# A vision tower on one core: patch matmuls with the image tile stationary

## The chip, the cores and the metric

The kernel runs on one core of a Trainium2 chip. The metric is the device time of one execution in microseconds; of the kernel before, three runs took 1017.16 to 1019.17 us, with a median of 1018.29 us. All arithmetic that matters here is in float32. TensorE is the matrix engine (its matmuls and its loads of the stationary operand are told apart in the profile as PE and PEld), VectorE is DVE, ScalarE is ACT, GpSimd is POOL and SyncE is SP.

## The reference, cut to what matters

128 images of 3 x 224 x 224 are cut into 64 patches of 28 x 28 pixels. Each patch becomes a token of 128 values; a class token goes ahead of the 64, and all are multiplied by the position table. Then come a windowed attention with residual, and a mixture-of-experts block.

```python
patches = X.reshape(B, C, N_PATCHES, PATCH, N_PATCHES, PATCH)
patches = patches.transpose(0, 2, 4, 1, 3, 5).reshape(B, N_PATCHES * N_PATCHES, IN_D)   # IN_D = 3*28*28
tokens = jnp.einsum('bpi,hi->bph', patches, W) + b
tokens = jnp.concatenate([cls, tokens], axis=1)
h = tokens * pos_embed[None, :, :]
h = h + _L0_attn_ref(_layernorm(h, axis=-1), L0_attn_W_c)
h = h + _L0_ffn_ref(_layernorm(h, axis=-1), ...)
```

## The kernel before

The program has three stages. Stage one (to about 490 us of the span) makes the tokens, the attention, the second layer norm and the router, and scatters each token's row to its two experts' places in memory. Stage two runs the experts, stage three gathers their rows and adds the shared and the final feed-forward. The change is in stage one alone.

Stage one goes over 16 groups of 512 tokens (8 images, four tiles of 128 tokens); one more tile holds the class tokens. Each engine runs its own loop over the groups, two groups to a pass, in an order that is written out by hand; semaphores tie the loops together.

**Patches.** SyncE loads the rows of the images so that a partition holds one pixel row of one colour (84 of 128 partitions); the last 7 of the 28 pixels of a patch row are moved by VectorE (`move_block`, L868) to partitions 96 to 127. So a patch is 21 column steps `s` with up to 116 values each; partitions 84 to 95 are a gap, set to zero once at start (`zero_gap`, L361). ScalarE copies four steps at a time into `xquad` (`copy_units`, L559), two steps side by side: a step's tile then lies with every second word. The 21st step is the contiguous tile `xlast`. TensorE's `patch` (L1304) has a half group (256 tokens) in six units, five of four matmuls and a last one of one; a group is twelve units. A matmul has the weights of its step, `wp[:, s]`, stationary, and 256 tokens of the tile moving, so the sums come out with the 128 features on the partitions, in one bank, `pa`. The weights are laid out at start: VectorE zeroes `wlaid` and copies into it together with ScalarE, 21 transposes (L1301) go to banks, ScalarE copies them to `wp`.

**From patches to h.** When the twelve units are through, ScalarE takes `pa` to `hF` with the bias added (`take_patch`, L576, L578). TensorE transposes `hF` in four tiles to `t1` (L1371), and VectorE multiplies `t1` by the positions, giving `h` with tokens on the partitions (L981).

**One group on TensorE** (`body`, L1364): transposes of `hF`; patch unit 0 of the next group; transposes of the attention's output of the group before (`t_th`); units 1 and 2; transposes of `xh`; unit 3; scores; units 4 to 7; transposes of the attention weights `a_bd`; unit 8; context; transposes of `z`; unit 9; gates (the router's matmuls, L1347); units 10 and 11; the attention's output head with the ranks (L1353 to L1361) in its midst. The counts of `xact_ready` and `xunit_used` pass the units between ScalarE and TensorE.

**One group on VectorE** (`body`, L956): `h`, its statistics and variance (L936 to L954); a block move; `xh` (L945), for which GpSimd raises the variance to the power -1/2 (L771); `h2` of the group before, its statistics; then, with block moves between, softmax (L1004 to L1021), `z`, and the routing from `lg` (L1035) to the positions `posg` (L1075). The next group's `h` follows. `link` counts steps of VectorE in `dve_step`, 23 a group.

Of the kernel before, what the change touches and what calls it, by code (L numbers as in the profile page):

```python
# [24 lines left out]
ALU = mybir.AluOpType  # L25
# [3 lines left out]
P = 128  # L29
D = 128  # L30
# [35 lines left out]
N_LOADS = 18  # L66
# [11 lines left out]
V_LG, V_LB, V_FG, V_FB, V_TB = V_FB2 + 1, V_FB2 + 2, V_FB2 + 3, V_FB2 + 4, V_FB2 + 5  # L78
V_END = V_TB + 1
# [19 lines left out]
def build(nc, consts, x, tok_w, tok_b, cls_tok, pos, w_c, ln_g, ln_b, r_w, r_b, ew1, eb1, ew2, eb2,  # L99
          sw1, sb1, sw2, sb2, f_g, f_b, fw1, fb1, fw2, fb2, out):  # L100
    with ExitStack() as ctx:
# [102 lines left out]
        xT, aT, cT, hF = (fm[:, i * GTOK:(i + 1) * GTOK] for i in range(4))  # L204
# [78 lines left out]
        gap_zeroed_dve, gap_zeroed_pool = sem("gap_zeroed_dve"), sem("gap_zeroed_pool")  # L283
        wp_ready = sem("wp_ready")
        x_loaded = [[sem(f"x_loaded{k}{u}") for u in range(HALVES)] for k in range(2)]
        hF_ready, t1_done, h_ready = sem("hF_ready"), sem("t1_done"), sem("h_ready")
# [74 lines left out]
        def zero_gap(eng, g, b, done):  # L361
# [22 lines left out]
        def _(sp):  # L384
            def load_x(g, k, u):

                for b in range(u * HIMG, (u + 1) * HIMG):
                    if isinstance(g, int) and g < 2:
                        for eng_zeroed, order in ((gap_zeroed_dve, DVE_GAPS), (gap_zeroed_pool, POOL_GAPS)):
                            if (g, b) in order:  # L390
                                sp.wait_ge(eng_zeroed, order.index((g, b)) + 1)
# [135 lines left out]
        def _(act):  # L527
# [6 lines left out]
                     (vecs[V_FB:V_TB], f_b.unsqueeze(0)), (vecs[V_TB:V_END], tok_b.unsqueeze(0)),  # L534
# [86 lines left out]
            def body(g, k, h, ahead=2, nt=GT):  # L621
# [21 lines left out]
                if ahead:  # L643
                    take_patch(g + 1)
# [6 lines left out]
            copy_units(1, 1, 0, 1)  # L651
            take_patch(0)
            copy_units(1, 1, 1, 4)
# [107 lines left out]
        def _(pool):  # L761
            pool.memset(neghalf[:, :], -0.5).then_inc(neghalf_set, 1)
            pool.wait_ge(neghalf_set, 1)
            for n in range(8):
                zero_gap(pool, *POOL_GAPS[n], gap_zeroed_pool)
            pool.wait_ge(wp_t, W_TILES)
            zero_gap(pool, *POOL_GAPS[8], gap_zeroed_pool)
            pool.wait_ge(gap_zeroed_pool, len(POOL_GAPS))
# [98 lines left out]
        def _(dve):  # L867
# [7 lines left out]
            for n in range(3):  # L875
                zero_gap(dve, *DVE_GAPS[n], gap_zeroed_dve)
# [19 lines left out]
            zero_gap(dve, *DVE_GAPS[3], gap_zeroed_dve)  # L896
            zero_gap(dve, *DVE_GAPS[4], gap_zeroed_dve)
            dve.wait_ge(w_laid, CH + CH * len(BLOCKS))
            zero_gap(dve, *DVE_GAPS[5], gap_zeroed_dve)
# [3 lines left out]
            zero_gap(dve, *DVE_GAPS[6], gap_zeroed_dve)  # L903
# [52 lines left out]
            def body(r, k, h_, nt=GT, attn=True, ahead=2):  # L956
# [338 lines left out]
        def _(pe):  # L1295
# [3 lines left out]
            pe.wait_ge(w_laid, CH + CH * len(BLOCKS))  # L1299
            for s in range(MAIN):  # L1300
# [277 lines left out]
```

## Time and profile before

| | |
|---|---|
| median of three runs | 1018.29 us (1017.16 to 1019.17) |
| the profiled execution, its own time | 1019.08 us |
| its span, first to last instruction | 1017.4 us |
| mean granted TensorE clock | 0.959 |
| busy: PE, PEld, DVE | 902.2 us (89%), 746.0 us (73%), 669.0 us (66%) |
| busy: ACT, POOL | 580.8 us (57%), 452.0 us (44%) |

The busy time of an engine is the time in which at least one of its instructions ran. Matmuls overlap in the pipeline, so a matmul's duration is longer than the time from one start to the next; the pace of a row of matmuls is read from the start of the row to the start of what follows it. A float32 matmul appears as two records, each with its own weight load; a float32 transpose is one. In a chain of waits each piece is followed back to what released it. "Idle before" in brackets is the time that the engine stood still ahead of an instruction, with what ended it.

### The profile page before, as it was taken

Reading aid. Unit: us, or ns where it says so; the run is one execution under the profiler, and the core shown is the slowest. Engines: PE = TensorE matmul, PEld = TensorE weight load, DVE = VectorE, ACT = ScalarE, POOL = GpSimd, SP = SyncE. Lnnn points to the kernel's source line nnn. Section 1 sums busy time; section 2 is a strip of 40 time slices with the busy share of each in tenths; the row PEclk is TensorE's granted clock in tenths of the full one; section 3 lists DMA queues with packets and bytes.
Section 4 is the critical chain, followed back from the end, with each engine's and each line's share of the span. In section 5 each row is a group of like instructions: output and inputs, shape, how many; then the busy total and the mean of one; then the engine's idle time right before and its main releaser. Section 6 shows DMA issues by size and latency. Waiting matters only on the chain.

```text
span 1017.4 us, 21122 instructions
## 1 busy us (share of the span) xinstructions
PE 902.2 (89%) x5346; PEld 746.0 (73%) x5346; DVE 669.0 (66%) x2129; ACT 580.8 (57%) x1024; POOL 452.0 (44%) x408
## 2 busy tenths in 40 slices
PE   1899999999999999975079999999999768999986
PEld 1678878787878888853069999999999545555554
DVE  8367888887878788864366666666666255656562
ACT  2556666676667666642145556565565446665654
POOL 6012555555555555544701222112222578877760
PEclk9999999999999999995589999999999979999999
DMA  9977899877777777111586888888887213333321
GB/s 241 243 217 218 245 250 252 233 223 218 223 223 223 221 224 215 42 41 47 174 281 202 244 247 247 243 253 246 243 251 224 69 54 88 85 90 86 100 68 34
DMA packets 208008, 186.39 MB, mean 183 GB/s; under 512 B 16909, under 2 KB 182378, under 8 KB 207722
## 3 DMA queue, kind: packets, MB, share of 16 engines
q1 hardware_dynamic: 192400, 156.82, 54.0%
q0 software_dynamic: 12256, 27.81, 8.4%
q10 hardware_dynamic: 3322, 1.44, 0.5%
q8 instruction: 10, 0.16, 0.1%
q14 instruction: 20, 0.16, 0.1%
HBM read 150.15 MB, written 35.85 MB: 183 GB/s over the span
## 4 chain that ended last, share of the span: by engine, by line
PE 57%; POOL 14%; DVE 13%; issue 11%; DMA 2%; SPq 1%; ACT 1%; DVEq 0%; POOLq 0%; ACTq 0%
PE bank L1312 21%; PE bank L1447 14%; PE bank L1436 11%; POOL region L838 9%; POOL rstd L771 4%; PE bank L1317 3%; PE bank L1425 2%; DVE region L873 1%; DMA region<-y_rows,gidx 1%; PE bank L1325 1%; PE bank L1333 1%; PE bank L1347 1%; DVE xh L945 1%; DVE region L364 1%; DVE st L936 1%
## 5 line engine op out<-in xcount | busy, mean ns | idle before, releaser
L1312 PE MATMUL bank<-xf,wp 128*128 128x256 f32 x1280 | 314.1, 391 | 1.4 <-ACT xf L570 1.4
L1312 PEld LDWEIGHTS bank<-xf,wp 128*128 128x128 f32 x1280 | 234.6, 190 | 43.6 <-ACT xf L570 1.7
L678 ACT ACTIVATE region<-bank,cols 128x256 f32<-128x256 f32 x320 | 135.3, 478 | 119.8 <-PE bank L1436 119.8
L771 POOL TENSOR_TENSOR rstd<-var,neghalf 128x4 f32<-128x4 f32 (+2 forms) x51 | 91.1, 1787 | 230.3 <-DVE var L954 147.7
L570 ACT ACTIVATE xf<-region 128x1024 f32<-128x1024 f32 x160 | 173.9, 1134 | 3.6 <-PE bank L1312 3.6
L787 POOL DMA_INDIRECT z_rows<-z,posg x130 | 150.2, 1155 | 37.6 <-issue 37.6
L816 POOL DMA_DIRECT2D y_rows<-region x80 | 58.0, 725 | 234.8 <-DVE region L1132 225.9
L1447 PE MATMUL bank<-region 128*128 128x128 f32 x1280 | 156.8, 276 | 0.0
L1447 PEld LDWEIGHTS bank<-region 128*128 128x128 f32 x1280 | 151.1, 193 | 0.0
L838 POOL DMA_INDIRECT region<-y_rows,gidx x130 | 131.6, 1012 | 39.8 <-issue 36.9
L1436 PE MATMUL bank<-parts 128*128 128x256 f32 x960 | 136.6, 292 | 3.8 <-DVE parts L1148 2.8
L1436 PEld LDWEIGHTS bank<-parts 128*128 128x128 f32 x960 | 121.8, 193 | 5.1 <-issue 4.6
L873 DVE COPY region<-region 32x1792 f32<-32x1792 f32 x96 | 105.3, 1097 | 10.8 <-DMA region<-in_x 7.9
L1474 PE MATMUL bank<-parts,wparts 128*128 128x512 f32 (+1 forms) x306 | 83.2, 417 | 17.4 <-DVE parts L1229 14.7
L1474 PEld LDWEIGHTS bank<-parts,wparts 128*128 128x128 f32 x306 | 56.4, 193 | 38.3 <-DVE parts L1229 18.2
L699 ACT ACTIVATE region<-bank,cols 128x512 f32<-128x512 f32 (+1 forms) x102 | 66.0, 668 | 19.3 <-PE bank L1474 19.2
L1509 PE MATMUL bank<-region 128*128 128x512 f32 (+1 forms) x136 | 63.7, 574 | 0.0
L1146 DVE CAST parts<-region 128x256 fp32r<-128x256 f32 x80 | 23.8, 298 | 60.0 <-ACT region L668 41.0
L1132 DVE TENSOR_TENSOR region<-bank,xf 128x256 f32<-128x256 f32 x80 | 34.0, 425 | 35.8 <-issue 29.5
L1141 DVE TENSOR_TENSOR parts<-region,parts 128x512 fp32r<-128x512 f32 x80 | 55.4, 692 | 2.7
L1317 PEld LDWEIGHTS bank<-cst,region 128*128 128x128 f32 x195 | 22.9, 142 | 36.8 <-issue 15.9
L668 ACT ACTIVATE region<-bank,cols 128x256 f32<-128x256 f32 x80 | 45.3, 566 | 7.3 <-PE bank L1425 7.3
(173 smaller groups left out, 1173.8 us busy)
## 6 DMA issues: line engine op xcount, KB each, us to landing
region<-in_x SPq DMA_DIRECT2D x384, 196.0 KB
region<-in_L_ffn_ew SPq DMA_DIRECT2D x160, 256.0 KB, 3.3
region<-z_rows SPq DMA_DIRECT2D x80, 128.0 KB, 2.9
y_rows<-region POOLq DMA_DIRECT2D x80, 128.0 KB, 3.1
out<-region SPq DMA_DIRECT2D x65, 64.0 KB
ht_dram<-hT SPq DMA_DIRECT2D x16, 256.0 KB, 3.5
r_dram<-rr SPq DMA_DIRECT2D x16, 256.0 KB, 2.0
region<-ht_dram SPq DMA_DIRECT2D x16, 256.0 KB, 5.5
```

The costliest lines, as they stand in the source:

```text
L570: ins = act.activation(xquad[i].rearrange("p q t j -> p t q j"), src[:, :, 4 * i:4 * i + 4].rearrange("p t (q j) -> p t q j", j=2), ACT.Copy)
L678: act.activation(ehT[n % 2][:, c], bank[1 + c][:, 0:EROWS], ACT.Silu, bias=bias[c])\
L699: act.activation(dst[:, 0:w], bank[b][:, 0:w], ACT.Silu, bias=bias).then_inc(u_used, 1)
L771: pool.tensor_tensor(dst, var, neghalf[:, 0:var.shape[1]], ALU.pow).then_inc(ready, 1)
L787: pool.indirect_dma_start(z_rows, bass.IndirectOffsetOnAxis(posg[k][:, n:n + 1], 0), z[k][:, t], None).then_inc(z_free[k], 16)
L838: pool.indirect_dma_start(gat[k][:, t, s], None, y_rows, bass.IndirectOffsetOnAxis(gidx[k][:, n:n + 1], 0)).then_inc(gathered[s][k], 16)
L873: dve.tensor_copy(dst, src).then_inc(block_moved, 1)
L1312: ins = pe.matmul(out_cols, wp[:, s], cols_in, start=s == 0, stop=s == MAIN - 1)
L1436: ins = pe.matmul(bank[1 + c][:, 0:EROWS], w[n % 2][:, c * P:(c + 1) * P], v[n % 2], start=i == 0, stop=i == len(terms) - 1)
L1447: ins = pe.matmul(bank[5 + n % 2][:, i * P:(i + 1) * P], ehT[n % 2][:, c, i * P:(i + 1) * P], w2b[n % 4][:, c], start=c == 0, stop=c == EC ...
L1474: ins = pe.matmul(dst, w[:, c * P:(c + 1) * P], v[:, 0:nt * P], start=i == 0, stop=i == len(terms) - 1)
L1509: ins = pe.matmul(bank[4][:, 0:nt * P], fw2_t[:, c], ffs[:, c, 0:nt * P], start=c == 0, stop=c == EC - 1)
```

## The change

In `patch`, the operands change places: a tile of 128 tokens of the image is stationary and the weights of the step move, 128 columns. A unit has two tiles, so there are twice as many matmuls, and the sums come out with tokens on the partitions. Each tile has its own bank, and there are two pairs of banks, used by alternate groups. ScalarE's `take_patch`, `hF` and the transposes to `t1` are left out; VectorE reads the sums from the banks in two operations. The bias is added by the matmul: the gap rows hold ones, and row 95 of the weights of step 0 is the bias, loaded by a DMA from ScalarE's queue. Other sums move to other banks, and two waits are added on TensorE: the first unit of a group waits for the `h` that was last read from the same banks, and the scores wait for `h2`, as `t4` and the scores now share a bank.

```diff
-N_LOADS = 18
+N_LOADS = 17
+ONE_ROW = FOURTH - 1
...
-        pa = bank[0]
-        t1, t2, s_ps, t3 = tiles_of(2), bank[3], tiles_of(1), bank[5]
-        c_ps, w_ps, t4, t5 = bank[2], bank[3], tiles_of(4), bank[5]
-        l_ps = bank[6][:, 0:GT * E].rearrange("p (t e) -> p t e", t=GT)
+        pa = [[bank[b][:, 0:HTOK].rearrange("p (u d) -> p u d", u=HALVES) for b in pair] for pair in ((0, 6), (1, 2))]
+        t2, s_ps, t3 = bank[3], tiles_of(4), bank[5]
+        c_ps, w_ps, t4, t5 = bank[5], bank[3], tiles_of(4), bank[3]
+        H2_STEP = 3
+        l_ps = bank[7][:, P:P + GT * E].rearrange("p (t e) -> p t e", t=GT)
...
-            eng.memset(xb[g][2 * 32:FOURTH, b * w:(b + 1) * w], 0.0).then_inc(done, 1)
+            eng.memset(xb[g][2 * 32:FOURTH, b * w:(b + 1) * w], 1.0).then_inc(done, 1)
...
             for dst, src in loads:
                 act.dma_start(dst, src).then_inc(ld_const, 16)
+            act.wait_ge(pads_zeroed, 1)
+            act.dma_start(wlaid[:, ONE_ROW, 0:1], tok_b.unsqueeze(1)).then_inc(bias_laid, 16)
             act.wait_ge(ld_w, 16)
-            act.wait_ge(pads_zeroed, 1)
...
-            def take_patch(g):
-                act.wait_ge(xunit_used, units_before(g, HALVES))
-                act.activation(hF[:, :], pa[:, :], ACT.Identity, bias=col(V_TB)).then_inc(hF_ready, 1)
...
-                if ahead:
-                    take_patch(g + 1)
...
-            copy_units(1, 1, 0, 1)
-            take_patch(0)
-            copy_units(1, 1, 1, 4)
+            copy_units(1, 1, 0, 4)
...
-                    dve.wait_ge(t1_done, r + 1)
-                    dve.tensor_tensor(h[k][:, :, :], t1, bc(pos_t[:, :].unsqueeze(1), [P, GT, D]), ALU.mult)\
-                       .then_inc(h_ready, 1)
+                    dve.wait_ge(xunit_used, units_before(r, HALVES))
+                    for t in range(HTOK // P):
+                        ins = dve.tensor_tensor(h[k][:, t:GT:HTOK // P], pa[k][t], bc(pos_t[:, :].unsqueeze(1), [P, HALVES, D]),
+                                                ALU.mult)
+                    ins.then_inc(h_ready, 1)
...
             pe.wait_ge(w_laid, CH + CH * len(BLOCKS))
+            pe.wait_ge(bias_laid, 16)
...
-            def patch(g, lo, hi):
-
+            def patch(g, k, lo, hi):
+
+                if lo == 0 and not (isinstance(g, int) and g < 2):
+                    pe.wait_ge(h_ready, g - 1)
                 for n in range(lo, hi):
                     u, i = divmod(n, UNITS)
                     pe.wait_ge(xact_ready, units_before(g, u) + (i + 1))
-                    out_cols = pa[:, u * HTOK:(u + 1) * HTOK]
                     for s in range(4 * i, min(4 * i + 4, MAIN)):
-                        cols_in = xquad[i][:, s % 4 // 2, :, s % 2] if i < QUADS else xlast[:, :]
-                        ins = pe.matmul(out_cols, wp[:, s], cols_in, start=s == 0, stop=s == MAIN - 1)
+                        for t in range(HTOK // P):
+                            own = slice(t * P, (t + 1) * P)
+                            cols_in = xquad[i][:, s % 4 // 2, own, s % 2] if i < QUADS else xlast[:, own]
+                            ins = pe.matmul(pa[k][t][:, u], cols_in, wp[:, s], start=s == 0, stop=s == MAIN - 1)
                     ins.then_inc(xunit_used, 1)
...
                 pe.wait_ge(xT_ready, g + 1)
+                pe.wait_ge(dve_step, g * DVE_STEPS + H2_STEP)
...
-                pe.wait_ge(hF_ready, g + 1)
-                transposes(lambda t: t1[:, t], lambda t: hF[:, t * P:(t + 1) * P], GT, t1_done)
                 patches(0, 1)
```

## Rows read from the trace of the kernel before

**Rows 1.** Table of stretches: us, busy by PE, PEld, DVE, ACT, POOL, clock, DMA

```profile
216.00:242.00 26.00, 25.91 (x139) 21.20 (x138) 21.21 (x76) 17.83 (x25) 13.41 (x11) 1.00 0.74 223
```

**Rows 2.** Chain of waits through one group: start us, length us, what

```profile
206.64 0.23 DVE lg L1035
...
211.71 0.15 DVE posg L1075
211.86 0.60 DVE h L981
...
214.17 1.94 POOL rstd L771
...
217.31 0.66 PE bank L1317 x4
...
219.78 0.89 PE bank L1325 x8
...
231.94 0.81 PE bank L1347 x8
232.77 0.24 DVE lg L1035
```

**Rows 3.** PE's waits over 14 groups, and one of them in order of time

```profile
PE bank L1317 <- DVE xh L945: 3.3, 7, 0.8
...
243.87 0.66 PE L1317 MATMUL bank<-cst,xh 128*128 128x128 f32 x4 [0.52 <-DVE xh L945]
```

**Rows 4.** Instructions in order of time, around the attention weights' end: start, length

```profile
225.30 0.85 DVE L1021 TENSOR_TENSOR a_bd<-s_t,rsm 64x256 f32<-64x256 f32 x2
...
226.39 0.60 PE L1317 MATMUL bank<-cst,a_bd 128*128 128x128 f32 x4
```

**Rows 5.** TensorE in order of time: hF's transposes and patch units, xcount is records

```profile
210.74 0.60 PE L1317 MATMUL bank<-cst,fm 128*128 128x128 f32 x4
211.18 1.98 PE L1312 MATMUL bank<-xf,wp 128*128 128x256 f32 x8
...
222.33 0.59 PE L1312 MATMUL bank<-xlast,wp 128*128 128x256 f32 x2
222.76 3.79 PE L1312 MATMUL bank<-xf,wp 128*128 128x256 f32 x16
```

**Rows 6.** TensorE in stage two, down projection and what follows it

```profile
603.43 1.95 PE L1447 MATMUL bank<-region 128*128 128x128 f32 x16
605.22 0.38 PE L1425 MATMUL bank<-cst,region 128*128 128x128 f32 x2
```

**Rows 7.** First weight load of a row of transposes: step 21, then contiguous

```profile
14.45 0.23 PEld L1301 LDWEIGHTS bank<-cst,region 128*128 128x128 f32 x1 [14.45 <-issue]
...
460.70 0.18 PEld L1317 LDWEIGHTS bank<-cst,a_bd 128*128 128x128 f32 x1 [4.58 <-DVE a_bd L1021]
```

**Rows 8.** VectorE in order of time: one operation of 512, two of 256

```profile
211.76 0.69 DVE L981 TENSOR_TENSOR h<-bank,pos_t 128x512 f32<-128x512 f32 x1
...
220.72 0.86 DVE L1004 TENSOR_TENSOR s_t<-bank,cst 64x256 f32<-64x256 f32 x2
```

**Rows 9.** Start of the kernel: weight transposes, constants' transpose, VectorE's last fill

```profile
14.48 4.76 PE L1301 MATMUL bank<-cst,region 128*128 128x128 f32 x21 [14.48 <-DVE region L894]
...
19.03 0.36 PE L1395 MATMUL bank<-cst,rr 93*128 93x93 f32 x1
...
24.55 1.55 DVE L364 MEMSET region<- 32x1792 f32 x1 [0.43 <-issue]
```

**Rows 10.** First group: end of its patches, eviction, h, transposes of xh

```profile
52.87 0.59 PE L1312 MATMUL bank<-xlast,wp 128*128 128x256 f32 x2
53.50 0.69 ACT L578 ACTIVATE fm<-bank,cols 128x512 f32<-128x512 f32 x1 [6.49 <-PE bank L1312]
...
54.94 0.69 DVE L981 TENSOR_TENSOR h<-bank,pos_t 128x512 f32<-128x512 f32 x1 [11.59 <-PE bank L1317]
...
60.46 0.66 PE L1317 MATMUL bank<-cst,xh 128*128 128x128 f32 x4
```

More of the change, by code:

```diff
@@ L77 @@
 V_FB2 = V_FB1 + EC
-V_LG, V_LB, V_FG, V_FB, V_TB = V_FB2 + 1, V_FB2 + 2, V_FB2 + 3, V_FB2 + 4, V_FB2 + 5
-V_END = V_TB + 1
+V_LG, V_LB, V_FG, V_FB = V_FB2 + 1, V_FB2 + 2, V_FB2 + 3, V_FB2 + 4
+V_END = V_FB + 1
 def constants():
@@ L203, in build @@
         fm = sb("fm", [P, max(4 * GTOK, TILES * TOPK * E)])
-        xT, aT, cT, hF = (fm[:, i * GTOK:(i + 1) * GTOK] for i in range(4))
+        xT, aT, cT = (fm[:, i * GTOK:(i + 1) * GTOK] for i in range(3))
         th = aT
@@ L282, in build @@
         xact_ready, block_moved, xunit_used = sem("xact_ready"), sem("block_moved"), sem("xunit_used")
-        gap_zeroed_dve, gap_zeroed_pool = sem("gap_zeroed_dve"), sem("gap_zeroed_pool")
-        wp_ready = sem("wp_ready")
+        gap_filled_dve, gap_filled_pool = sem("gap_filled_dve"), sem("gap_filled_pool")
+        wp_ready, bias_laid = sem("wp_ready"), sem("bias_laid")
         x_loaded = [[sem(f"x_loaded{k}{u}") for u in range(HALVES)] for k in range(2)]
-        hF_ready, t1_done, h_ready = sem("hF_ready"), sem("t1_done"), sem("h_ready")
+        h_ready = sem("h_ready")
         var1_ready, rstd1_ready, xh_ready, vp_ready = sem("var1_ready"), sem("rstd1_ready"), sem("xh_ready"), sem("vp_ready")
@@ L359, in block_parts, with fill_gap @@
             return buf[FOURTH:P, :, n * EXTRA:(n + 1) * EXTRA], buf[lo:hi, :, MAIN:PATCH]
-        def zero_gap(eng, g, b, done):
+        def fill_gap(eng, g, b, done):
             w = XCOLS // GIMG
-            eng.memset(xb[g][2 * 32:FOURTH, b * w:(b + 1) * w], 0.0).then_inc(done, 1)
+            eng.memset(xb[g][2 * 32:FOURTH, b * w:(b + 1) * w], 1.0).then_inc(done, 1)
         def units_before(g, u):
@@ L388, in load_x @@
                     if isinstance(g, int) and g < 2:
-                        for eng_zeroed, order in ((gap_zeroed_dve, DVE_GAPS), (gap_zeroed_pool, POOL_GAPS)):
+                        for eng_zeroed, order in ((gap_filled_dve, DVE_GAPS), (gap_filled_pool, POOL_GAPS)):
                             if (g, b) in order:
@@ L764, in _ @@
             for n in range(8):
-                zero_gap(pool, *POOL_GAPS[n], gap_zeroed_pool)
+                fill_gap(pool, *POOL_GAPS[n], gap_filled_pool)
             pool.wait_ge(wp_t, W_TILES)
-            zero_gap(pool, *POOL_GAPS[8], gap_zeroed_pool)
-            pool.wait_ge(gap_zeroed_pool, len(POOL_GAPS))
+            fill_gap(pool, *POOL_GAPS[8], gap_filled_pool)
+            pool.wait_ge(gap_filled_pool, len(POOL_GAPS))
             def rstd(var_ready, n, dst, var, ready):
@@ L875, in _ @@
             for n in range(3):
-                zero_gap(dve, *DVE_GAPS[n], gap_zeroed_dve)
+                fill_gap(dve, *DVE_GAPS[n], gap_filled_dve)
             dve.memset(wlaid, 0.0).then_inc(pads_zeroed, 1)
@@ L895, in _ @@
                                     wnat[:, c, y:y + rows, MAIN:PATCH]).then_inc(w_laid, 1)
-            zero_gap(dve, *DVE_GAPS[3], gap_zeroed_dve)
-            zero_gap(dve, *DVE_GAPS[4], gap_zeroed_dve)
+            fill_gap(dve, *DVE_GAPS[3], gap_filled_dve)
+            fill_gap(dve, *DVE_GAPS[4], gap_filled_dve)
             dve.wait_ge(w_laid, CH + CH * len(BLOCKS))
-            zero_gap(dve, *DVE_GAPS[5], gap_zeroed_dve)
+            fill_gap(dve, *DVE_GAPS[5], gap_filled_dve)
             for j in range(len(BLOCKS)):
@@ L902, in _ @@
             dve.wait_ge(wp_t, W_TILES)
-            zero_gap(dve, *DVE_GAPS[6], gap_zeroed_dve)
+            fill_gap(dve, *DVE_GAPS[6], gap_filled_dve)
             dve.wait_ge(ld_id, 16)
@@ L1367, in patches @@
                     if ahead:
-                        patch(g + 1, lo, hi)
-                pe.wait_ge(hF_ready, g + 1)
-                transposes(lambda t: t1[:, t], lambda t: hF[:, t * P:(t + 1) * P], GT, t1_done)
+                        patch(g + 1, 1 - k, lo, hi)
                 patches(0, 1)
@@ L1402, in _ @@
             pe.matmul(w_ps[:, 0:P], wc[:, 1], xclsT, start=True, stop=True).then_inc(w_done, 1)
-            patch(0, 0, HALVES * UNITS)
+            patch(0, 0, 0, HALVES * UNITS)
             body(0, 0, 0, nt=1)
```

2 lines of the change are left out of this document (1 added, 1 removed).

## The prediction, made before the changed kernel was run

> **What bounds the kernel now.** I read the page's list of busy times first, then the table of stretches, the chain of waits inside one group, PE's waits, and last the single rows. In the first stage, which the change touches, TensorE looks like the bound: it is busy for 25.91 of 26 us in a stretch as long as a group [rows 1]. That share does not say which wait ends last. The chain of one group does [rows 2]. From 206.64 to 217.31 us it runs through VectorE, with one GpSimd operation in it (the power for `rstd`): from the router's logits `lg`, over the ranks and positions, to `h`, its statistics and `xh`. From 217.31 to 232.75 it runs through TensorE: the transposes of `xh`, scores, seven patch units, context and gates, up to the next `lg` at 232.77. So a period (26.13 us here) is a VectorE part of 10.67 us and a TensorE part of 15.46 us. In the VectorE part TensorE has work too, and it finishes that work early: it then waits for `xh`, 3.3 us in all over 14 groups, 0.52 us in the group shown, where a pass of VectorE's two-group loop begins [rows 3]. What TensorE saves ahead of the transposes of `xh` therefore makes that wait longer and nothing else. In the TensorE part there is one more guard: the attention weights `a_bd` end at 226.15 us and TensorE turns to them at 226.39 [rows 4], so a faster TensorE gains at most about 0.2 us between `xh` and there.
>
> **The change, part by part.**
>
> *The four transposes of hF and ScalarE's eviction go.* On TensorE that is 0.44 us a group (210.74 to 211.18 in [rows 5]). They lie in the VectorE part. `h` waits for them in name, but VectorE has its own rank work until then: in the chain `h` follows `posg` with no wait for TensorE [rows 2]. In the steady groups I cost this removal at nothing; the wait for `xh` takes it.
>
> *The patch matmuls.* Before, a unit of four matmuls with 256 moving columns is eight records; sixteen records take 3.63 us (222.76 to 226.39), 227 ns each. The unit with the contiguous tile takes 0.43 us for two, 215 ns each [rows 5]. So a moving operand that takes every second word costs 12 ns for 256 columns read in two passes, 512 reads. After, a unit is eight matmuls with 128 columns, sixteen records, and the moving operand is the contiguous weights. Each record also needs a load of 128 columns of its own. The nearest row is the experts' down projection, float32, 128 columns, a fresh contiguous stationary each time: sixteen records in 1.79 us (603.43 to 605.22), 112 ns each [rows 6]. That is the floor, and the step that the image tile must be loaded with every second word is not in it. No row shows a load of that form. Scaled from the moving operand (12 ns for 512 reads) a load of 128 reads pays 3 ns, so 115 ns; if the load reads its columns twice, 6 ns, so 118. From far away: at start the weights are transposed from a stationary with a step of 21 words, and their first load takes 0.23 us where a contiguous one takes 0.18 [rows 7], 50 ns more, so 162 ns is the far end. Below 112 nothing in the trace goes with a load per record.
> I take 115, nearest to the row with the same step. A unit is then 16 x 0.115 = 1.84 us against 1.815: 0.025 us longer. The last unit is 4 x 0.112 = 0.45 against 0.43. In the TensorE part stand six whole units and one last: 6 x 0.025 + 0.02 = +0.17 us a group. The five units in the VectorE part add 0.12 us, less than the 0.44 that went: no cost.
> The row of the moving operand speaks on one rule: the Trainium skill, "Advanced Engine Details and Errata", SBUF Cachelines, says that two hits on a 16-byte line absorb the latency. A step of two words gives two hits, so by the rule the load is free and the sum would be that of 112 ns (the first rival). The trace disagrees for the moving operand, 227 against 215 ns; for loads no run here shows it yet.
>
> *h in two operations.* VectorE now writes `h` from two banks: two operations of 256 elements for one of 512. One of 512 lasts 0.69 us [rows 8] and holds the chain for 0.60 [rows 2], so its last 0.09 us lie beside its successor. Two of 256 from PSUM, on half the partitions each, take 0.86 us one after the other, with no overlap [rows 8]; with the overlap of `h` they take 0.77. That is 0.08 to 0.17 us more than one. I take 0.08, by the row of `h` itself, whose partitions the two share; it stands on the VectorE part, where nothing hides it: +0.08 us a group.
>
> *New waits.* The patch of group g+1 waits for `h` of g-1, done a whole group before. The scores wait for `h2` (the banks are shared now): `h2` is one operation of the size of `h`, right behind `xh` on VectorE, while TensorE has the transposes and a unit ahead of the scores (217.31 to 219.78 in [rows 2]), so nothing. Queued behind it would be the scores and four units; if it came late, softmax would wait too. Writing ones instead of zeros into the gap costs the same.
>
> *The bias load at start.* One more DMA on ScalarE's queue ahead of the weight transposes. These run from 14.48 us for 4.76 us. The operation at 19.03 us waits for all of ScalarE's loads, so these had landed by then. Should the bias land as late as that, the transposes end near 23.8 us, still ahead of VectorE's fill of 24.55 us that waits for them [rows 9]. Nothing, and 4.5 us at the worst if that cover were gone.
>
> *The first group.* Here the removed steps are on the path. The last patch matmul ends at 53.46 us; ScalarE evicts from 53.50, TensorE transposes, and VectorE starts `h` at 54.94 after an idle of 11.59 us [rows 10]. Now `h` can start at about 53.54: 1.40 us earlier, less 0.08 for the second operation, so -1.32. `xh` is followed directly by TensorE at 60.46; with the transposes gone TensorE is there as early. The first patch runs some 71 records at full rate: 142 x 0.115 - 71 x 0.227 = +0.21. Start: -1.11 us.
>
> **The sum.** 15 TensorE parts (14 periods and the first group) x 0.17 = +2.55; 15 x 0.08 for `h` (the last group's included) = +1.20; start -1.11. Total +2.6 us on the profiled execution of 1019.08 us (span 1017.4), so 1021.7; that execution is 0.8 us above the median of the runs, 1018.29, so the forecast is 1020.9 us. Stages two and three only shift.
>
> **Rivals.**
> 1. *The load with a step is free* (112 ns). A unit is 0.025 us shorter: 6 x -0.025 + 0.02 = -0.13 a group, within the 0.2 us that the attention weights allow. 15 x (-0.13 + 0.08) = -0.75, start -1.32 - 0.21 = -1.53: -2.3 us, 1016.0. For it: a load has the time of a whole record, and the read is only a part of it. Against: 112 is already above the 108 ns that contiguous columns take (half of 215), so loads seem to set that pace, and a longer read shows.
> 2. *The load reads twice* (118 ns). A unit +0.073: +0.46 a group, 15 x (0.46 + 0.08) = +8.1, start -1.32 + 0.64 = -0.68: +7.4 us, 1025.7. For it: a record takes the time of two passes (215 ns are 512 columns at 2.4 GHz), and the load may be read for each.
> 3. *TensorE's sum is what counts.* All savings arrive: 0.44 + 10 x 0.025 - 0.04 = 0.65 us a group, 14 x 0.65 + 1.5 = -10.6 us, 1007.7. For it: the busy share [rows 1]. Against: the waits for `xh` [rows 3] and the chain. It decides only if VectorE's part had 0.65 us of slack; it has none.
> 4. *The step costs a load its far end* (162 ns). A unit takes 2.59 us, +0.78; ten units a group +7.8, less 0.44 and the 0.3 us of idle: +7.1 a group, about +106 us, 1124. Against: that row has a step of 21 words, and with a step of two the moving operand paid 12 ns for four times as many reads.
> The Trainium skill, "Perfetto Trace Analysis", Identifying the Most-Contended Engine, judges TensorE by the share of its weight loads, not of its matmuls; by it the doubled loads are what to watch. In the stretch they are busy 21.20 of 26 us with half as many [rows 1]: the trace agrees that little room is left.
>
> **How the numbers follow.** Forecast 0.38, rival 1 0.27, rival 2 0.22, rival 3 0.08, rival 4 0.05. About 0.2%, 2 us, is what a measurement tells from no change: the bounds are 1016.25 and 1020.33 us. Rival 1 lies on the lower bound and is split; of the forecast some 0.13 falls below the upper. Faster: 0.13 + 0.08 = 0.21. Same: 0.14 + 0.13 = 0.27. Slower: 0.25 + 0.22 + 0.05 = 0.52. Rival 2 with the upper price of `h` (0.09 x 15 = 1.3 more) gives 1027; below, rival 1 with more of the attention guard gives 1014.5. The range is 1014.5 to 1028. The forecast's own range is 1019 to 1023.
>
> **What would show it.** In the changed profile, the pace of sixteen patch records (1.79, 1.84 or 1.89 us a unit) settles forecast and rivals 1, 2 and 4. TensorE's wait for `xh` must grow to 0.5 us and more a group, with the chain still through `lg`, `h`, `rstd` and `xh`; if the wait is gone, rival 3 or 4. `h` as two operations should end 0.08 us later after `posg`. `h` of the first group should start near 53.6 us, and the weight transposes still near 14.5 us, or the bias holds them. A period other than 26.1 to 26.6 us, moved by more than 0.6 us, makes the prediction wrong.

## The result, and the profile after

The changed kernel takes 1026.95 us, the median of ten runs (1024.81 to 1030.11); ten runs of the kernel before beside it have 1019.23 us (1017.16 to 1021.42). The ratio is 1.0077, with an interval of 1.0061 to 1.0093: slower by 0.8%, 7.7 us. The profiled execution took 1026.59 us with a span of 1024.8 us, 7.4 us more than the span before, and its mean granted clock is 0.95. Below, the two spans are compared.

First the page of the changed kernel: busy time and share by engine, then the patch matmuls and their weight loads as groups (count, busy time, mean ns, idle time before them and its releaser).

```profile
PE 906.0 (88%) x6626; PEld 807.3 (79%) x6626; DVE 671.6 (66%) x2145; ACT 569.9 (56%) x1008; POOL 452.3 (44%) x408
...
L1313 PE MATMUL bank<-wp,xf 128*128 128x128 f32 x2560 | 324.8, 283 | 1.4 <-ACT xf L573 1.4
L1313 PEld LDWEIGHTS bank<-wp,xf 128*128 128x128 f32 x2560 | 314.5, 198 | 8.4 <-issue 6.6
```

Compared with the table of before, the loads are busy for 61 us more and the matmuls for 4 us more. A stretch as long as the one in [rows 1], at the same place of the program, reads:

```profile
218.00:244.00 26.00, 25.69 (x215) 24.46 (x215) 20.51 (x77) 16.53 (x25) 13.03 (x11) 1.00 0.75 221
```

TensorE has 215 records where it had 139, its loads are busy for 24.46 of 26 us where they were for 21.20, and its clock is granted in full, as before. TensorE's own busy time even fell, from 25.91 to 25.69 us; that column could not have told the cost.

The chain of waits through one group of the changed kernel (start, length, what), which answers to [rows 2]:

```profile
209.07 0.23 DVE lg L1032
...
214.15 0.14 DVE posg L1072
...
214.54 0.42 DVE h L977
...
216.68 1.94 POOL rstd L766
...
219.81 0.66 PE bank L1318 x4
220.47 1.88 PE bank L1313 x16
222.35 0.89 PE bank L1327 x8
223.25 6.10 PE bank L1313 x52
...
234.88 0.81 PE bank L1349 x8
235.72 0.24 DVE lg L1032
```

It is the same chain: VectorE's part from `lg` to `xh`, then TensorE's part from the transposes of `xh` to the next `lg`. A period is 26.65 us, where the same one took 26.13; the other of VectorE's two groups takes 27.03 for 26.57. The time that was added lies where the table puts it:

| stretch, us | before | after | difference |
|---|---|---|---|
| start of the span to the first `lg` | 74.93 | 75.07 | +0.14 |
| 14 periods, `lg` to `lg` | 368.19 | 374.97 | +6.78 (0.48 each) |
| after the last of them, nearly all of it in the last group (25.23 to 25.69) | | | +0.5 |
| in one period: `lg` to the transposes of `xh` | 10.67 | 10.75 | +0.08 |
| transposes of `xh` to those of `a_bd` | 9.08 | 9.37 | +0.29 |
| transposes of `a_bd` to `lg` | 6.39 | 6.53 | +0.14 |

The two stretches of TensorE hold six whole patch units and one last unit. Rows of TensorE and VectorE in order of time (start, length; in brackets the idle time ahead of the row and what ended it):

```profile
219.81 0.66 PE L1318 MATMUL bank<-cst,xh 128*128 128x128 f32 x4 [0.31 <-DVE xh L940]
220.31 2.05 PE L1313 MATMUL bank<-wp,xf 128*128 128x128 f32 x16
222.19 1.06 PE L1327 MATMUL bank<-xs,fm 128*128 128x128 f32 x8
...
227.88 0.85 DVE L1018 TENSOR_TENSOR a_bd<-s_t,rsm 64x256 f32<-64x256 f32 x2
229.18 0.60 PE L1318 MATMUL bank<-cst,a_bd 128*128 128x128 f32 x4
...
246.85 0.66 PE L1318 MATMUL bank<-cst,xh 128*128 128x128 f32 x4 [0.70 <-DVE xh L940]
```

From the start of a unit's row to the next row are 222.19 - 220.31 = 1.88 us: sixteen records, 118 ns each. Before, a unit took eight records of 227 ns, 1.815 us in all [rows 5]. TensorE's wait for `xh` grew: 0.31 and 0.70 us for the two groups of a pass, 0.09 and 0.52 before. The attention weights `a_bd` end at 228.73 and TensorE turns to them 0.45 us later; before, it was 0.24 us [rows 4].

### The profile page after: what moved, and what is told of

Its sections match the earlier page's. It is cut to its first block, busy times and chain, and to the rows that moved or that the text cites. A ratio compares the mean times of both kernels' runs of the same rounds, so it can differ in the third digit from the quotient of the medians.

```text
span 1024.8 us, 23691 instructions
## 1 busy us (share of the span) xinstructions
PE 906.0 (88%) x6626; PEld 807.3 (79%) x6626; DVE 671.6 (66%) x2145; ACT 569.9 (56%) x1008; POOL 452.3 (44%) x408
## 4 chain that ended last, share of the span: by engine, by line
PE 56%; POOL 15%; DVE 13%; issue 11%; DMA 2%; SPq 1%; ACT 0%; DVEq 0%; POOLq 0%; ACTq 0%
PE bank L1313 21%; PE bank L1447 14%; PE bank L1436 11%; POOL region L833 10%; POOL rstd L766 4%; PE bank L1318 3%; DVE region L868 2%; PE bank L1425 2%; PE bank L1349 1%; PE bank L1335 1%; PE bank L1327 1%; DVE xh L940 1%; DVE st L931 1%; DVE i L1039 1%; PE bank L1509 1%
## 5 line engine op out<-in xcount | busy, mean ns | idle before, releaser
L1313 PE MATMUL bank<-wp,xf 128*128 128x128 f32 x2560 | 324.8, 283 | 1.4 <-ACT xf L573 1.4
L1313 PEld LDWEIGHTS bank<-wp,xf 128*128 128x128 f32 x2560 | 314.5, 198 | 8.4 <-issue 6.6
L673 ACT ACTIVATE region<-bank,cols 128x256 f32<-128x256 f32 x320 | 134.8, 478 | 120.5 <-PE bank L1436 120.5
L1425 PE MATMUL bank<-cst,region 128*128 128x128 f32 x160 | 31.4, 279 | 20.8 <-DMA region<-z_rows 20.8
```

Source lines behind the costliest of these rows:

```text
L673: act.activation(ehT[n % 2][:, c], bank[1 + c][:, 0:EROWS], ACT.Silu, bias=bias[c])\
L1313: ins = pe.matmul(pa[k][t][:, u], cols_in, wp[:, s], start=s == 0, stop=s == MAIN - 1)
```

## Experiments

Periods and pace per record, read from each kernel's profile in the same way; ratios are to the kernel before on the same chip:

| kernel | ratio (interval) | ns a record | two periods, us |
|---|---|---|---|
| changed kernel | 1.0077 (1.0061 to 1.0093) | 118 | 26.65, 27.03 |
| 1, contiguous load | 0.9982 (0.9963 to 1.0000) | 112 | 26.07, 26.45 |
| 2, every fourth word | 1.2851, two runs | 233 | |
| 3, kernel before, contiguous moving | 0.9953 (0.9936 to 0.9970) | 215 to 216 | 25.84, 26.25 |
| 4, weights stationary, no transposes | 0.9998 (0.9980 to 1.0016) | 227 | 26.13, 26.57 |
| 5, block move earlier | 1.0020 (1.0001 to 1.0039) | 118 | 26.31, 26.71 |
| 6, kernel before, block move earlier | 0.9948 (0.9933 to 0.9963) | 227 | 25.83, 26.13 |
| 7, ScalarE reads every 28th word | 1.0279 (1.0244 to 1.0313) | 112 | 28.2 |
| 8, ScalarE writes apart | 1.0141 (1.0104 to 1.0178) | 112 | 27.3 |
| 9, one bank for the sums | 1.0068 (1.0039 to 1.0097) | 118 | 26.58 |
| 10, bias by ScalarE | 1.0095 (1.0058 to 1.0131) | 118 | 27.84 (first) |
| 11, 10 with other stores later | 1.0075 (1.0043 to 1.0108) | 118 | |

**1. Contiguous load.** The step of the stationary tile is taken away, and nothing else; the products are then of the wrong pixels.

```diff
-    cols_in = xquad[i][:, s % 4 // 2, own, s % 2] if i < QUADS else xlast[:, own]
+    cols_in = xflat[i][:, s % 4, own] if i < QUADS else xlast[:, own]
```

> The changed kernel, with one edit: the image tile that a patch matmul loads is 128 neighbouring words of the unit's tile, not every second word, so the products are of the wrong pixels; instructions, counts, waits and ScalarE's copies are as they were. Theory (the step of two words makes each load longer, and the load sets the pace): sixteen patch records take 1.79 us instead of 1.88 (112 ns each instead of 118), the stretch from the transposes of xh to the next lg falls from 15.9 us to 15.3, the period by 0.57 us, and the time by 15 x 0.57 + 0.9 at start, 9 us, to about 1018 us. Rival (the pace comes from what else the new form has: two loads per 256 tokens, alternating banks, moving weights): 118 ns stay, and 1027 us. Rival two (the guard of the attention weights holds the stretch): 112 ns, but only 0.2 us less per group, 1023 us.

It took 1018.42 us (ten runs). PE's wait for `xh` over 13 groups (us, times, longest), one turn to `xh`, and two units in a row:

```profile
PE bank L1319 <- DVE xh L941: 11.5, 13, 1.4
...
216.09 0.66 PE L1319 MATMUL bank<-cst,xh 128*128 128x128 f32 x4 [0.70 <-DVE xh L941]
...
221.49 3.74 PE L1314 MATMUL bank<-wp,xf 128*128 128x128 f32 x32
225.07 0.60 PE L1319 MATMUL bank<-cst,a_bd 128*128 128x128 f32 x4
```

Thirty-two records stand in 3.58 us, 112 ns each, the pace of a contiguous load in [rows 6]. The wait for `xh` grows to 11.5 us, from 6.4 in the changed kernel. The time is 8.5 us below the changed kernel's, and beside the kernel before on its own chip the ratio is 0.9982 where the changed kernel has 1.0077. So the step of two words in the load is the whole loss; the rest of the change leaves the kernel about where it was.

**2. Every fourth word.** Why does a step of two cost a load 6 ns? A step of four puts each word in a stretch of four words of its own.

```diff
-    cols_in = xquad[i][:, s % 4 // 2, own, s % 2] if i < QUADS else xlast[:, own]
+    cols_in = xfour[i][:, own, s % 4] if i < QUADS else xlast[:, own]
```

> The changed kernel, loading every fourth word of the unit's tile instead of every second (the products are of the wrong pixels), so that each word of a load stands on a 16-byte line of its own. It tells what the load's price hangs on. If it grows with the lines touched as from one word to two (112 to 118 ns for 32 more lines): 130 ns a record, unit 2.08 us, about 1048 us. If a lone word costs the 0.89 ns that a line cost the moving operand (227 ns for 256 lines) and the load reads once: some 166 ns, unit 2.66 us, about 1135 us; if it reads twice: 228 ns, about 1280 us.

It took 1312.12 us (two runs). One unit in its trace:

```profile
261.65 3.89 PE L1314 MATMUL bank<-wp,xf 128*128 128x128 f32 x16
265.38 1.06 PE L1328 MATMUL bank<-xs,fm 128*128 128x128 f32 x8
```

Sixteen records in 3.73 us are 233 ns each. The moving operand with a step of two gives the scale: its 256 columns stand in 128 stretches of four words, and the prediction takes them as read twice, so the 227 ns of [rows 5] are 256 stretches at 0.887 ns. If a load pays the same 0.887 ns for each stretch that it touches, 128 columns with a step of four need 128 x 0.887 = 114 ns if they are read once, and 227 if they are read twice. Measured were 233. With a step of two the load touches 64 stretches, twice: 64 x 2 x 0.887 = 114, and 118 were measured; contiguous loads take 112. So a float32 load pays as for two readings of its columns, which is the price that rival 2 had. Whether it does read twice is not shown: one reading at twice the price, 233 / 128 = 1.82 ns a stretch, gives 116 ns for the step of two and fits as well. With two readings the measured loads stand 4 to 6 ns above the product; what these are the runs don't show.

The Trainium skill, "Advanced Engine Details and Errata", SBUF Cachelines, says that lines have 16 bytes and that two hits on a line absorb the latency. The runs agree on the line of four words, as the step of 21 words in [rows 9] costs no more than the step of four (21 transposes in 4.55 us, 217 ns each), and on a heavy price at one hit, 233 ns. Two hits absorb nearly all of it, and not the whole: 118 against 112 ns in the load and 227 against 215 in the moving operand, and here the rest was the loss.

**3. The kernel before with a contiguous moving operand.** The products are of the wrong pixels here too. This asks what the same step had cost before the change, and whether the attention weights stop TensorE when it gets faster.

```diff
-    cols_in = xquad[i][:, s % 4 // 2, :, s % 2] if i < QUADS else xlast[:, :]
+    cols_in = xflat[i][:, s % 4] if i < QUADS else xlast[:, :]
```

> The kernel before, with the moving operand read as 256 neighbouring words of the unit's tile instead of every second (wrong pixels). Theory (the step costs the moving operand 12 ns a record, and the attention weights guard the stretch behind xh): records at 215 ns, a unit 0.096 us shorter; from the transposes of xh to those of the attention weights only 0.17 us less, behind them 0.19 less, 0.36 us a group, 5.4 us in all, 1014.5 us, with TensorE now waiting for the attention weights. Rival (no such guard): 0.58 us a group, 9 us, 1011 us.

It took 1016.04 us (five runs). Its rows around the attention weights, and its waits for `xh`:

```profile
PE bank L1318 <- DVE xh L946: 8.1, 13, 1.2
...
219.87 3.62 PE L1313 MATMUL bank<-xf,wp 128*128 128x256 f32 x16
223.49 0.66 PE L1318 MATMUL bank<-cst,a_bd 128*128 128x128 f32 x4
```

TensorE now turns to `a_bd` 0.06 us after their end, so it has come to the guard of [rows 4]. A unit is 0.09 us shorter. The four units ahead of `a_bd` save 0.36 us, and the stretch got 0.18 shorter, from 9.08 to 8.90 us: the guard has the rest. The two behind it save 0.18, and 0.11 of that is seen. The periods fell by 0.29 and 0.32 us. The kernel before took 1020.8 us beside it; 0.9953 of the 1019.23 it has over its first ten runs is 1014.4 us, the time that goes with the guard.

**4. Weights stationary again, without transposes.** The removed steps alone: the operands stand as before, `hF`, its eviction and its transposes stay out, and `h` is read in one operation; it then holds the sums untransposed, so the result is not the reference's.

```diff
-    ins = pe.matmul(pa[k][t][:, u], cols_in, wp[:, s], start=s == 0, stop=s == MAIN - 1)
+    cols_in = xquad[i][:, s % 4 // 2, :, s % 2] if i < QUADS else xlast[:, :]
+    ins = pe.matmul(bank[(0, 6)[k]][:, u * HTOK:(u + 1) * HTOK], wp[:, s], cols_in, start=s == 0, stop=s == MAIN - 1)
```

> The changed kernel with the weights stationary and 256 tokens moving again, into one bank per group; h is taken straight from these sums in one operation of 512, so the transposing of the sums is left out and h holds them untransposed. ScalarE's eviction and the four transposes stay out, the bias row and all banks' places and waits stay in. Theory (what TensorE saves ahead of the transposes of xh is worth nothing): patch pace 227 ns as in the kernel before, the wait for xh 0.5 to 1 us a group instead of 0.09 to 0.52, periods 26.1 and 26.6 us as before; start about 0.7 us earlier than before; 1018.5 us. Rival (TensorE's sum is what counts): 0.44 us a group less, periods near 25.9 us, 1011 us.

It took 1020.3 us (ten runs), no different from before.

```profile
PE bank L1314 <- DVE xh L940: 9.6, 13, 1.3
```

The periods are within a hundredth those of before, 26.13 and 26.57. The 0.44 us a group that TensorE no longer spends [rows 5] stand in its waits for `xh`: 0.54 and 0.96 us for 0.09 and 0.52 before. That is the prediction's "I cost this removal at nothing", measured.

**5 and 6. A block move ahead of the wait for the logits.** If VectorE's part is on the path, then shortening it must shorten the period in both kernels. One of VectorE's block moves between `lg` and the next `h` is put ahead of the wait for the gates, where VectorE stands idle. The edit is the same in the changed kernel (5) and in the kernel before (6).

```diff
+                move_next(2)
                 dve.wait_ge(l_done, r + 1)
...
-                move_next(2)
```

> The changed kernel with VectorE's third block move (1.10 us between m2 and gsm, in the chain from lg to h) put ahead of the wait for the router's logits, where VectorE stands idle for 3.06 us a group. Theory (VectorE's part from lg to xh sets when TensorE may go on): the part gets shorter until the rank sums, which TensorE delivers about 3.45 us after lg, are what pp waits for: 0.33 us a group, seen as a shorter wait of TensorE for xh (0.31 to about 0), 15 x 0.33 = 5 us, 1022 us. Rival (TensorE's own work has become the bound with 118 ns a record): TensorE's wait for xh vanishes without the period getting shorter by more than 0.1 us, 1026 us.

> The kernel before, with VectorE's third block move put ahead of the wait for the router's logits, as in the run of the changed kernel with that edit (1022.8 us, 4 less). Theory (VectorE's part from lg to xh is in the way of a TensorE that works at 227 ns per 256 tokens and could do a group in 26.04 us): TensorE's wait for xh (0.09 and 0.52 us) goes, all periods come to about 26.05 us, 14 x 0.3 = 4 us less, about 1016 us and faster than both kernels. Rival (the kernel before was TensorE's own bound): no change, 1020 us.

5 took 1022.84 us (ten runs), 6 took 1015.96 us (five runs). PE's waits for `xh` and VectorE's for the ranks (`pp`) over 14 groups, in 5:

```profile
PE bank L1317 <- DVE xh L940: 2.1, 5, 0.6
...
DVE pp L1057 <- PE bank L1362: 10.9, 14, 0.8
```

And the same in 6:

```profile
PE bank L1316 <- DVE xh L945: 0.4, 1, 0.4
...
DVE pp L1060 <- PE bank L1360: 10.1, 14, 0.7
```

In 5 `lg` to `h` fell from 5.13 to 4.79 us, and the two periods by nearly the same, from 26.65 and 27.03 to 26.31 and 26.71. In 6 they fell by 0.30 and 0.44. So VectorE's part is on the path in both kernels. A block move lasts 1.09 us, and 0.30 to 0.44 came through: without it VectorE reaches the ranks early and waits for TensorE, up to 0.8 us a group, where the changed kernel without the edit waits for them 0.5 us in all, over the 14 groups. The waits for `xh` are almost gone in 6, so there TensorE's sum begins to count as well. 6 is faster than both kernels, by 0.5% against the one before.

**7 and 8. Steps laid apart by ScalarE.** The load is contiguous if ScalarE's copy lays each step's tile by itself. In 7 it then reads every 28th word and writes in a row; in 8 it reads four neighbours and writes them to four places.

```diff
-    ins = act.activation(xquad[i].rearrange("p q t j -> p t q j"),
-                         src[:, :, 4 * i:4 * i + 4].rearrange("p t (q j) -> p t q j", j=2), ACT.Copy)
+    ins = act.activation(xquad[i], src[:, :, 4 * i:4 * i + 4].rearrange("p t s -> p s t"), ACT.Copy)
```

```diff
+    ins = act.activation(xquad[i].rearrange("p s t -> p t s"), src[:, :, 4 * i:4 * i + 4], ACT.Copy)
```

> The changed kernel, with ScalarE's copy writing each of the four steps as 256 neighbouring words (its read then takes every 28th word), so that the stationary tile is contiguous and the result is that of the reference. Theory: as in the run before, 112 ns a record, if ScalarE's copy of a unit (1.13 us) gets no longer than about 1.8 us: ten copies a group, and ScalarE has 8 us to spare in 26; 1018 us. Rival: the copy is twice as long (2.2 us), ScalarE comes up to 28 us a group and sets the period: 1045 us or more.

> The changed kernel with contiguous stationary tiles again and the reference's result, but ScalarE's copy reads four neighbouring pixels at a time, as in the changed kernel, and spreads its writes over the four steps' 256 words (in the run with steps apart it was the read that jumped, and a copy took 2.11 us instead of 1.14). Theory (a jumping read costs ScalarE, a jumping write not): copies stay near 1.14 us, patch records at 112 ns, period as in the run with flat loads, 26.07 and 26.45 us, time 1018 us. Rival (each word on a line of its own costs ScalarE on either side): copies near 2.1 us, ScalarE sets the period at 28.2 us, 1048 us.

7 took 1048.37 us and 8 took 1034.89 us (four runs each). ScalarE's copies as a group (least, median, most ns of one), in the changed kernel, then 7 with PE's wait and a stretch, then 8 with PE's wait:

```profile
L573 ACT ACTIVATE xf<-region x160: 1111/1139/1165, 31.2 to 448.1; 128x1024 f32<-128x1024 f32 x160
```

```profile
PE bank L1312 <- ACT xf L573: 12.0, 34, 0.4
...
L573 ACT ACTIVATE xf<-region x160: 2061/2112/2169, 30.9 to 469.4; 128x1024 f32<-128x1024 f32 x160
...
218.00:246.00 28.00, 26.18 (x218) 24.14 (x218) 21.00 (x76) 26.50 (x25) 14.19 (x10) 1.00 0.71 211
```

```profile
PE bank L1312 <- ACT xf L573: 10.0, 37, 0.4
...
L573 ACT ACTIVATE xf<-region x160: 1967/2022/2232, 30.9 to 456.2; 128x1024 f32<-128x1024 f32 x160
```

TensorE gets its 112 ns, and ScalarE pays for it: a copy takes 2.11 or 2.02 us for 1.14, whether its words stand apart where it reads or where it writes. ScalarE is busy for 26.50 of 28 us in 7 and becomes the bound. The side by side layout of two steps, which costs TensorE 6 ns a record, saves ScalarE almost half of each copy. In 8 the copies are as long as its rival expected, but the time is 13 us less than that rival's figure; its periods are 27.3 us where those of 7 are 28.2.

**9. One bank for the sums.** Are the two banks, between which records alternate, a part of the pace? Here all four tiles have one bank, and `h` is one operation again.

```diff
-    ins = pe.matmul(pa[k][t][:, u], cols_in, wp[:, s], start=s == 0, stop=s == MAIN - 1)
+    at = HALVES * u + t
+    ins = pe.matmul(pa[k][:, at], cols_in, wp[:, s], start=n == s == t == 0,
+                    stop=n == HALVES * UNITS - 1 and t == HTOK // P - 1)
```

> The changed kernel with the sums of a group in one bank (the accumulation started once per group, the other columns' first sums overwrite), so that h is one VectorE operation of 512 again. Theory (the second operation stands on VectorE's part): h ends 0.07 us earlier after lg, 15 x 0.07 = 1.1 us less, 1025.9 us; the pace of the patch records stays at 118 ns, so alternating banks is not its cause. Rival (alternating banks slow the records): the pace falls towards 112 ns and the time by up to 8 us.

It took 1027.72 us (six runs).

```profile
L976 DVE TENSOR_TENSOR h<-bank,pos_t x16: 682/692/692, 53.8 to 454.7; 128x512 f32<-128x512 f32 x16
...
DVE region L868 <- DMA region<-in_x: 5.8, 2, 3.1
```

The pace stays at 118 ns, so the banks have no part in it. `h` ends 5.81 us after `lg`, as before the change, for 5.88 in the changed kernel: the second operation costs 0.07 us. The gain of that doesn't arrive in the time, as VectorE waits 5.8 us for images in the first groups and the first period is 27.59 us.

**10 and 11. The bias off TensorE's first wait.** At start, the trace of the changed kernel shows the weight transposes waiting for the bias (TensorE, GpSimd and VectorE in order of time):

```profile
15.20 4.75 PE L1299 MATMUL bank<-cst,region 128*128 128x128 f32 x21 [15.20 <-DMA region<-in_L_tok_b]
...
20.02 1.58 POOL L366 MEMSET region<- 32x1792 f32 x1 [6.41 <-PE bank L1299]
...
20.09 2.46 DVE L868 COPY region<-region 32x1792 f32<-32x1792 f32 x1
...
25.27 1.55 DVE L366 MEMSET region<- 32x1792 f32 x1 [0.43 <-issue]
...
32.34 11.88 PE L1313 MATMUL bank<-wp,xf 128*128 128x128 f32 x80 [1.45 <-ACT xf L573]
...
54.57 0.76 DVE L977 TENSOR_TENSOR h<-bank,pos_t 128x256 f32<-128x256 f32 x2 [11.20 <-PE bank L1313]
```

The transposes start at 15.20 us for 14.48 [rows 9]. The kernel before has, at the same place:

```profile
19.30 1.58 POOL L364 MEMSET region<- 32x1792 f32 x1 [5.70 <-PE bank L1301]
...
20.10 1.74 DVE L873 COPY region<-region 32x1792 f32<-32x1792 f32 x1
```

GpSimd's fill of the gap waits for the transposes and moves from 19.30 to 20.02 us. VectorE's first block copy of this row starts at 20.09 either way. Before, 0.78 us of the fill lie beside it and it takes 1.74 us; after, 1.51 us of the fill and 2.46 us. A copy with nothing beside it takes 1.09. So the copy is longer by 0.65 and 1.37 us, nearly as long as the fill lies beside it, and the difference, 0.72 us, is what VectorE's last fill (24.55 [rows 9] to 25.27) and the first patch (31.62 to 32.34) are late. The Trainium skill, "SBUF — State Buffer", Who interferes with whom, says that VectorE's copy can take a port pair which GpSimd shares, and that whoever is second then stands still for the whole instruction of the other; the trace agrees, with 1.37 of 1.51 us lost.

In 10 the bias lands early in a column of its own, and ScalarE copies it into the row; in 11, in addition, SyncE's thirteen stores of zeros go behind the loads of the third group's images.

```diff
+            act.dma_start(bias_col[:, :], tok_b.unsqueeze(1)).then_inc(bias_laid, 16)
...
-            act.dma_start(wlaid[:, ONE_ROW, 0:1], tok_b.unsqueeze(1)).then_inc(bias_laid, 16)
+            act.wait_ge(bias_laid, 16)
+            act.activation(wlaid[:, ONE_ROW, 0:1], bias_col[:, :], ACT.Copy).then_inc(w_laid, 1)
```

> The changed kernel, with the bias fetched as a column by the first DMA of ScalarE's queue and put into the laid-out weights by a small ScalarE copy, in place of the DMA that waits for the zeroed rows. Theory (the bias's DMA is what holds the weight transposes from 14.48 to 15.20 us, and GpSimd's fill behind them then stands beside VectorE's block copy for longer): transposes at 14.5 us, first patch matmul at 31.6 instead of 32.3, time 0.7 us less, 1026.2 us. Rival (the first patch waits for the image loads, not for this): transposes earlier, first patch still at 32.3, 1027 us. By the times alone the two can't be told apart, by the trace they can.

> The changed kernel with the bias as a column (first patch matmul at 31.2 us in the run before, but a first full period of 27.84 instead of 26.13 us, as VectorE waited for the image of group 2) and with SyncE's 13 stores of zeros, which stood ahead of the loads of group 2 on its queue, put behind them. Theory (those loads, issued at 57.7 us there instead of 54.0, are what took the start's gain back): they are issued from 46.7 us on, no wait of VectorE for the image after 50 us, first lg near 73.4 us instead of 75.07, time 1.7 us less than the changed kernel, 1025.2 us. Rival (the transfers themselves are too slow at the start, whatever their order): VectorE waits for the image all the same and the time stays at 1027 to 1029 us.

10 took 1029.47 us (four runs), 11 took 1028.2 us (five runs). The start of 10, VectorE's waits and SyncE's stores; then VectorE's waits in 11:

```profile
14.48 4.28 PE L1301 MATMUL bank<-cst,region 128*128 128x128 f32 x21 [14.48 <-DVE region L892]
31.16 9.08 PE L1315 MATMUL bank<-wp,xf 128*128 128x128 f32 x61 [1.44 <-ACT xf L576]
...
DVE region L871 <- DMA region<-in_x: 8.7, 2, 5.3
...
46.66 10.96 SPq L423 DMA_DIRECT2D z_rows<-zeros  x13
```

```profile
DVE region L871 <- DMA region<-in_x: 1.1, 1, 1.1
```

In 10 the start came earlier as wanted: the transposes at 14.48 us, the first patch at 31.16, the first `h` at 52.84 (54.57 in the changed kernel). Then VectorE waited 8.7 us for images, and the first `lg` came at 75.60 us, 0.53 later than in the changed kernel. In 11 the waits behind the first `h` are nearly gone and the first `lg` comes at 74.70, 0.37 us earlier than in the changed kernel, yet the time is no better; by the last `lg` 0.17 us of that is left (475.56 for 475.73), which is less than the times can tell. The images are moved at full share of the DMA engines up to about 54 us, so an earlier start of the compute meets transfers that are not there yet. Why SyncE's stores took 10.96 us in 10, and 6.99 in the changed kernel, these runs don't show; neither theory gave this course.

## Why the prediction was right, and which of its steps failed

**Right: the side, the mechanism and the wide range.** Slower held most of the chance, 0.52, and 1026.95 us lies in the range of 1014.5 to 1028, near its upper end; the forecast's own range, 1019 to 1023, was missed. The path ran where it was put, through VectorE's part and TensorE's part; 5 and 6 show that by shortening the first.

**Wrong: the price of the load with a step.** "I take 115, nearest to the row with the same step" is the step that failed. It measured 118 ns. The forecast scaled the moving operand's 12 ns for 512 reads to one reading of the load's 128 columns; the load pays as for two (experiment 2). The unit was to be 0.025 us longer and became 0.065 to 0.073, which over six units is +0.43 us a group in place of +0.17. This term alone, 14 times 0.26, is 3.6 us of the 4.8 that the forecast lacks on the profiled execution (+2.6 for +7.4). Rival 2 had the right price and gave 1025.7 us. That its +7.4 us is the measured figure to the tenth is partly luck: a group moved by 0.48 us on average for its 0.54, and the bias and the last group, which it did not have, about make up for that. Experiment 1 shows the other side: with 112 ns, the condition of rival 1, the kernel takes 1018.42 us; rival 1 gave 1016.0, without the 0.72 us of the bias.

**Wrong: the far end of rival 4.** Its 162 ns came from the length of one first load [rows 7], and the second of those rows stands where the granted clock is 0.50. By their pace, the 21 transposes of [rows 9] take 217 ns each where the four contiguous ones of [rows 5] take 110, so what a load of lone words costs was in the rows; experiment 2 has 233. The forecast did not use this end.

**Wrong: the bias at nothing.** The landing was expected as late as 19.03 us and VectorE's fill at 24.55 was taken as cover. The bias landed at 15.20 and yet 0.72 us came through. The cover was read from one waiter only: GpSimd's fill waits for the same transposes, and where it lies beside VectorE's copies it makes them longer, so that VectorE reaches its own fill later. The row of GpSimd at 19.30 us was not read: it shows the waiter, and the copy beside it shows the price.

**Wrong in size: the first group.** -1.11 us was forecast to the end of this start. `h` of the first group started 0.37 us earlier than in [rows 10], where 1.40 was expected less 0.21 for the patches; 0.72 of the rest is the bias and most of what remains the load's price. By the first `lg` it was +0.14 us. Of the span, another +0.5 us fell behind the last period, which no term had. In that last group the transposes of `xh` fell on a lower clock. Rows of the changed kernel:

```profile
459.45 1.11 PE L1318 MATMUL bank<-cst,xh 128*128 128x128 f32 x4 [3.72 <-DVE xh L940]
...
455.00:460.00 5.00, 1.21 (x7) 0.97 (x8) 3.62 (x16) 0.02 (x1) 1.04 (x1) 0.71 0.00 0
460.00:465.00 5.00, 2.63 (x11) 1.94 (x9) 2.61 (x13) 1.08 (x2) 2.75 (x3) 0.50 0.01 3
```

The granted clock falls within the stretch from 455 to 460 us (0.71 in the mean) and is 0.50, 1.2 GHz, behind it. The four transposes last 1.11 us, where in the kernel before they last 0.66, as in the steady groups. In both the engine had been idle for nearly 4 us ahead of them (3.72 here, 3.79 before). From their start to the scores are 2.28 us for 1.83, and the rest of this last period is the same to 0.02 us, so the 0.45 us is the +0.5. It does not hang on the change: in 3 and 6, where the operands stand as before, the same four transposes last 1.11 and 1.12 us after the same 3.79 us of idle. In the profiled execution of the kernel before, the granted clock fell later, between 452 and 454 us (0.90 in the mean).

**Right: the steps costed at nothing.** The transposes of `hF` and the eviction are worth nothing in the steady groups (experiment 4); the first `lg` of that kernel stands 1.17 us earlier, at 73.76 for 74.93, so they count at the start, as forecast. The new waits do not show: between 75 and 450 us `xh` is the only thing that TensorE's table of waits names.

**Right: `h` in two operations.** +0.08 us a group was forecast, 0.07 measured, in the two kernels with one operation and with two (experiment 9).

**Right: the guard of the attention weights.** A faster TensorE runs into it (experiment 3); in the changed kernel, where TensorE is slower, the gap ahead of it grew from 0.24 to 0.45 us.

**Wrong, of the signs named:** The wait for `xh` was to grow to 0.5 us and more a group; it did in one group of a pass (0.70) and not in the other (0.31). "A period moved by more than 0.6 us" did not come; a forecast whose periods were to move by 0.25 us should have named a smaller bound. The periods moved by 0.46 to 0.52 us, twice the forecast's term.

## What to carry to other kernels

To change which operand is stationary is to change which one is read by the loads: price the load's access, in stretches of four words touched and as for two readings, before the columns saved are counted. What an engine saves in a part of the period in which it later waits for another engine is worth nothing, and a busy share of 98% doesn't show that; the chain does. Ahead of a start whose transfers bind, work moved earlier is given back as a wait.

## What the runs showed of the hardware

A float32 matmul is two records, and each pays for the load as if it read its 128 columns twice: 112 ns contiguous, 118 with a step of two words, 233 with a step of four. One estimate fits these and the moving operand's 227 ns with a step of two to within 6 ns: about 0.89 ns for each stretch of four words that is touched in each of two readings, once that is more than the time of the columns themselves. ScalarE's copy of 1024 words a partition goes from 1.14 us to 2.11 where it reads words apart and to 2.02 where it writes them apart. VectorE's copy of a block takes 1.09 us by itself and nearly stands still beside a fill by GpSimd: 1.74 and 2.46 us with 0.78 and 1.51 us of the fill beside it.
